# Windowed attention on one core: matmul order, separate buffers for x, folded sums of y, and four images in one turn of the loop

## The diff under test

The order of TensorE's work in a step is changed: the first transposes of x come ahead of the values, and the first scores of the next strip ahead of the transposes of P. x is loaded into two buffers in turn, three strips ahead, and the last strip of an image, for its statistics, into a buffer of its own at step 2; its statistics move from step 14 to step 13. GpSimd folds y's seven columns of sums into one, and TensorE reduces that with one matmul for each of the two sums, one step later. The next image's pivot is formed with a diagonal matrix, y's row forms leave the last step for step 1 of the next image, and the outer loop holds four images. The diff, cut to its core:

```diff
--- before.py
+++ after.py
@@ -49,6 +49,9 @@
 NCG = C // CG
 ROWS = 3 * C
 
+
+IMAGES_A_TURN = 4
+
...
-            xin = sbb("xin", [H, WS, C])
+            xin = [sbb(f"xin{u}", [H, WS, C]) for u in range(2)]
+            x_last_in = sbb("x_last_in", [H, WS, C])
...
+            y_fold = sbb("y_fold", [H, 2, C])
-            pivot_bc = sbb("pivot_bc", [C, 128])
+            pivot_new = sbb("pivot_new", [C, 1])
+            pivot_diag = sbb("pivot_diag", [C, C])
+            ones = sbb("ones", [C, H])
...
-            B_STAT, B_Y_SUMS, B_X_LAST = 2, 1, (1, 7)
+            B_STAT, B_Y_SUMS, B_X_LAST = 2, 2, (7, 2)
...
             def walk(eng, step):
                 def image(n, prev, ahead, last_ahead):
-                    first = 2 if prev else 4
+                    first = 4
...
                 image(0, False, True, True)
-                with eng.Fori(1, NI - 2) as n:
-                    image(n, True, True, True)
+                image(1, True, True, True)
+                with eng.Fori(0, (NI - 4) // IMAGES_A_TURN) as k:
+                    for i in range(IMAGES_A_TURN):
+                        image(IMAGES_A_TURN * k + i + 2, True, True, True)
                 image(NI - 2, True, True, False)
...
-                        if isinstance(j, int) and j >= NW - 2:
-                            load(xin, n + 2, j - (NW - 2), xin_loaded)
+                        u = (q + 1) % 2
+                        if isinstance(j, int) and j >= NW - 3:
+                            load(xin[u], n + 2, j - (NW - 3), xin_loaded[u])
                         else:
-                            load(xin, n + 1, j + 2, xin_loaded)
+                            load(xin[u], n + 1, j + 3, xin_loaded[u])
+                    if isinstance(j, int) and j == 2 and ahead:
+                        if not (isinstance(n, int) and n == 0):
+                            for half in range(2):
+                                sp.wait_ge(x_last_done[half], n)
+                        load(x_last_in, n + 1, NW - 1, x_last_loaded)
...
-                def sum_strip(t, u, n, first):
+                def fold_sums(n, part):
+
+                    if part == 0:
+                        pool.wait_ge(y_summed, 4 * NW * (n + 1))
+                        nc.gpsimd.tensor_tensor(y_acc[:, :, 0:3], y_acc[:, :, 0:3], y_acc[:, :, 3:6], ALU.add).then_inc(y_folded, 1)
+                        pool.wait_ge(y_folded, 4 * n + 1)
+                        nc.gpsimd.tensor_tensor(y_acc[:, :, 0], y_acc[:, :, 0], y_acc[:, :, 6], ALU.add).then_inc(y_folded, 1)
+                    else:
+                        pool.wait_ge(y_folded, 4 * n + 2)
+                        nc.gpsimd.tensor_tensor(y_acc[:, :, 0], y_acc[:, :, 0], y_acc[:, :, 1], ALU.add).then_inc(y_folded, 1)
+                        if not (isinstance(n, int) and n == 0):
+                            pool.wait_ge(y_sums_mm, n)
+                        pool.wait_ge(y_folded, 4 * n + 3)
+                        nc.gpsimd.tensor_tensor(y_fold[:, :, :], y_acc[:, :, 0], y_acc[:, :, 2], ALU.add).then_inc(y_folded, 1)
+
+                def sum_strip(t, u, n, first, between=None):
...
                         nc.gpsimd.tensor_tensor(y_dev[:, 1], y_dev[:, 0], y_dev[:, 0], ALU.mult).then_inc(y_summed, 1)
+                        if between is not None:
+                            power(between)
                         nc.gpsimd.tensor_tensor(y_acc[:, 0], y_acc[:, 0], y_dev[:, 0], ALU.add).then_inc(y_summed, 1)
...
                         subtract(t, i)
-                    if isinstance(j, int) and j == NW - 2:
-                        power(n + 1)
                     if prev:
                         if isinstance(j, int) and j == 0:
                             sum_strip(t - 1, 1 - u, n - 1, False)
+                            fold_sums(n - 1, 0)
                         else:
-                            sum_strip(t - 1, 1 - u, n, isinstance(j, int) and j == 1)
+                            if isinstance(j, int) and j == 1 and not (isinstance(n, int) and n == 0):
+                                fold_sums(n - 1, 1)
+                            sum_strip(t - 1, 1 - u, n, isinstance(j, int) and j == 1, n + 1 if isinstance(j, int) and j == NW - 2 else None)
...
                         evac_k(t + 1, 0, 1)
                     if prev:
                         evac_oT(t - 1, 1)
-                    if last:
+                    if last and more:
+                        pivot_out(n + 1)
+                    if isinstance(j, int) and j == 1 and not (isinstance(n, int) and n == 0):
+                        rows_out(n - 1)
+                    if last and not more:
                         rows_out(n)
-                        if more:
-                            pivot_out(n + 1)
+                    if ahead:
+                        evac_xT(t + NW + 1, ahead_of(n, j)[1], t + 2)
                     for i in range(NCH):
                         exponentials(t, i)
-                    if ahead:
-                        evac_xT(t + NW + 1, ahead_of(n, j)[1], t + 2)
                     if more:
                         evac_v(t + 1, 1 - u)
...
                     nc.vector.tensor_copy(stat_bc[:, :, :], stat[:, :, 1:2].broadcast_to([C, 3, 128])).then_inc(agg_copy, 1)
-                    nc.vector.tensor_tensor(pivot_bc[:, :], stat[:, 0, 0:1].broadcast_to([C, 128]),
-                                            pivot_add[:, :].broadcast_to([C, 128]), ALU.add).then_inc(agg_copy, 1)
+
+                def next_pivot(i):
+
+                    dve.wait_ge(norm_ready, i + 1)
+                    nc.vector.tensor_tensor(pivot_new[:, :], stat[:, 0, 0:1], pivot_add[:, :], ALU.add).then_inc(pivot_ready, 1)
+                    dve.wait_ge(pivot_ready, 2 * i + 1)
+                    nc.vector.tensor_scalar(pivot_diag[:, :], ident[0:C, 0:C], pivot_new[:, :], None, ALU.mult).then_inc(pivot_ready, 1)
 
...
                     if prev:
                         normalise_out(t - 1, 1)
+                    if end_near:
+                        channel_statistics(n + 1, (n + 2) * NW, ahead)
                     row_max(t, 1)
                     row_max(t, 2)
-                    if end_near and ahead:
+                    if isinstance(j, int) and j == NW - 3 and ahead:
                         x_statistics_last(n + 1)
                     if more:
                         for i in range(2):
                             move_queries(t + 1, i)
                     if end_near:
-                        channel_statistics(n + 1, (n + 2) * NW, ahead)
-                    if isinstance(j, int) and j == 1 and not (isinstance(n, int) and n == 0):
+                        channel_spread(n + 1)
+                    if isinstance(j, int) and j == 2 and not (isinstance(n, int) and n == 0):
                         y_moments(n - 1)
                     if more:
                         for i in range(2):
                             move_keys(t + 1, i)
                     if end_near:
-                        channel_spread(n + 1)
+                        group_variance(n + 1)
                     if more:
                         move_values(t + 1, 1 - u)
-                    if end_near:
-                        group_variance(n + 1)
                     if prev:
                         residual(t - 1, 1 - u, *before(n, j))
+                    if more:
+                        add_bias(t + 1, 0, 0 if last else kind_of(j + 1 if isinstance(j, int) else j))
                     if end_near:
                         scale_and_shift(n + 1)
+                        next_pivot(n + 1)
+                    if end_near if isinstance(n, int) and n == NI - 1 else last:
                         broadcast_y_statistics(n + 1)
                     if ahead:
                         move_xT(t + NW + 1, ahead_of(n, j)[1], t + 2)
-                    if more:
-                        add_bias(t + 1, 0, 0 if last else kind_of(j + 1 if isinstance(j, int) else j))
...
-                def transpose_x(n, j, t, b):
-
-                    pe.wait_ge(xin_loaded, xin_ahead(n, j))
+                def transpose_x(n, j, t, b, u):
+
+                    pe.wait_ge(xin_loaded[u], xin_ahead(n, j, u))
                     if b == 0:
                         after(pe, bias_added[0], t)
                     else:
                         for i in range(2):
                             after(pe, k_evac[1][i], t + 1)
                             after(pe, k_evac[2][i], t + 1)
-                    transpose_half(xin, B_X[b], b, xT_done[b])
-
-                def transpose_x_last(n, j, t):
-
-                    pe.wait_ge(xin_loaded, xin_ahead(n, j))
-                    after(pe, bias_added[0], t)
-                    transpose_half(xin, B_X_LAST[0], 0, x_last_done[0])
+                    transpose_half(xin[u], B_X[b], b, xT_done[b])
+
+                def transpose_x_last(n, t):
+
+                    pe.wait_ge(x_last_loaded, 16 * 2 * len(ROW_CUTS) * (n + 1))
```

(125 more changed lines are left out.)

## The computation

```python
# x: (32, 112, 112, 96) float32
# layer 0: shifted-window attention (7x7 windows, shift 3, 3 heads of 32)
#          on the group-normalised image (_gn: 32 groups of 3 channels, per image)
x = x + attention(_gn(x), qkv_w, qkv_b, proj_w, proj_b, bias_table)
    # x = roll(x, (-3, -3)); windows of 49 tokens
    # q, k, v = split(xw @ qkv_w + qkv_b); attn = softmax(q*scale @ k^T + bias + mask)
    # out = (attn @ v) @ proj_w + proj_b; roll back
# layer 1: depthwise 5x5 convolution as a gate, again on the group-normalised image
x = x + conv_gate(_gn(x), kernel, alpha, bias)
    # gate = conv(x)*alpha + bias; gate*x + x
```

## Where the time went without the edit

| what | value |
|---|---|
| median of 3 runs (lowest to highest) | 8602.24 us (8585.02 to 8626.39) |
| the profiled execution: its time / its span | 8593.54 us / 8591.7 us |
| PE, PEld busy | 7827.1 us (91%), 6522.7 us (76%) |
| DVE, ACT, POOL busy | 6169.5 us (72%), 5832.9 us (68%), 5262.5 us (61%) |
| stretch 150 to 6700 us (attention): PE busy | 6328.76 of 6550 us |
| the 28 matmuls of y's sums (line 1021), once an image | 2.46 us |
| from the start of one such group to the next image's | 3019.48 to 3225.64 us, 206.16 us |

### Its profile

One profiled execution on the slowest core, in us unless ns is written; L12 is line 12 of the kernel. 1 busy time (PEld: TensorE's weight loads), 2 busy tenths in 40 slices (PEclk: granted clock), 3 DMA queues, 4 the chain that ended last, 5 costly groups with the idle time before them and its releaser, 6 DMA issues. The chain is left out here.

```text
span 8591.7 us, 343377 instructions
## 1 busy us (share of the span) xinstructions
PE 7827.1 (91%) x115691; PEld 6522.7 (76%) x115691; DVE 6169.5 (72%) x11808; ACT 5832.9 (68%) x10835; POOL 5262.5 (61%) x4155
## 2 busy tenths in 40 slices
PE   7999999999999999999999999999999477778776
PEld 5877777777777777777777777777788467777776
DVE  6888887778777787878788888788788344444443
ACT  5666666666666666666666666666666488888886
POOL 4666666666666666666666666666667355555554
PEclk9999999999999999999999999999999799999998
DMA  4322222222222222222222222222232599998897
GB/s 128 81 77 76 77 76 76 74 74 77 75 76 74 77 77 74 75 78 76 78 78 75 78 76 78 76 78 78 75 80 65 141 200 201 197 196 194 193 196 165
DMA packets 1097646, 879.60 MB, mean 102 GB/s; under 512 B 958885, under 2 KB 981976, under 8 KB 1091844
## 3 DMA queue, kind: packets, MB, share of 16 engines
q1 hardware_dynamic: 1092868, 850.63, 40.8%
q0 software_dynamic: 3584, 13.69, 0.4%
HBM read 509.56 MB, written 355.49 MB: 101 GB/s over the span
## 5 line engine op out<-in xcount | busy, mean ns | idle before, releaser
L548 ACT ACTIVATE k_sb<-psum,b_keys 32x392 f32<-32x392 f32 x2048 | 1145.6, 582 | 1174.7 <-PE psum L936 1123.9
L1286 PE MATMUL psum<-z,band 128*64 128x112 f32 x24576 | 1392.5, 270 | 449.4 <-ACT z L1263 367.6
L1286 PEld LDWEIGHTS psum<-z,band 128*64 128x64 f32 x24576 | 1261.8, 143 | 580.1 <-ACT z L1263 485.8
L1263 ACT ACTIVATE z<-y_img,rows 128x116 f32<-128x116 f32 x3072 | 1484.4, 581 | 301.1 <-DMA y_img<-y_patch 226.9
L488 POOL TENSOR_TENSOR y_dev<-y_strip,pivot_row 112x672 f32<-112x672 f32 x480 | 773.8, 1612 | 1438.4 <-DVE y_strip L785 1438.4
L1295 POOL TENSOR_TENSOR y_img<-gated_z,y_img 128x464 f32<-128x464 f32 x512 | 957.7, 1897 | 872.3 <-DVE gated_z L1316 872.1
L456 POOL TENSOR_TENSOR t_sb<-t_sb,mx 113x441 f32<-113x441 f32 (+1 forms) x1536 | 1258.0, 845 | 348.5 <-DVE mx L754 348.4
L936 PE MATMUL psum<-k_sb,q_sb 96*49 96x147 f32 x16384 | 1362.7, 299 | 0.7 <-issue 0.3
L1316 DVE SCALAR_TENSOR_TENSOR gated_z<-psum,small,z 128x464 f32<-128x464 f32 x768 | 538.3, 701 | 996.6 <-PE psum L1286 993.2
L936 PEld LDWEIGHTS psum<-k_sb,q_sb 96*49 96x49 f32 x16384 | 994.1, 128 | 304.2 <-issue 293.0
L746 DVE TENSOR_TENSOR t_sb<-psum,bias_sb 113x441 f32<-113x441 f32 (+1 forms) x1536 | 856.5, 558 | 229.4 <-PE psum L936 227.5
(11 more groups left out here) (94 smaller groups left out, 12590.7 us busy)
## 6 DMA issues: line engine op xcount, KB each, us to landing
y_img<-y_patch SPq DMA_DIRECT2D x128, 1392.0 KB, 11.6
out<-y_img SPq DMA_DIRECT2D x512, 294.0 KB
xres<-in_x SPq DMA_DIRECT2D x485, 252.0 KB
xin<-in_x SPq DMA_DIRECT2D x470, 252.0 KB
y_patch<-y_strip SPq DMA_DIRECT2D x1152, 70.9 KB
y_patch<-y_strip SPq DMA_DIRECT2D x384, 73.5 KB
y_patch<-y_strip SPq DMA_DIRECT2D x288, 60.8 KB
xres<-in_x SPq DMA_DIRECT2D x485, 34.1 KB
```

The source lines that it names most:

```text
L548: nc.scalar.activation(dst, src, ACT.Identity, bias=shift).then_inc(k_evac[h][i], 1)
L1263: zz = nc.scalar.activation(z[g % 3][:, i, :], img[:, c, :], ACT.Identity, bias=rows[u][:, 2, c:c + 1], scale=rows[u][:, 1, c:c + 1])
L1286: mm = nc.tensor.matmul(conv_bank(g)[rows_, BLK * i + b0:BLK * i + b0 + OUTB], band[:, block, CG * g + i, rows_], z[g % 3][:, i, NWB * blo ...
```

## A guess before measuring

TensorE was taken to set the pace in the attention stage, its matmuls filling a strip's 11.70 us. Savings on turns, buffers, loop, y sums and clock made 555 us, less 100 for new waits: 8150 us, 7980 to 8400.

## On the chip

The edit saved 4.9% of the run time.

The changed kernel takes 8175.39 us (median of 4 runs, 8153.29 to 8178.35) against 8596.33 us before: a ratio of 0.9505, with a 95% interval of 0.9485 to 0.9524, or 421 us less. The forecast was 8150 us.

The account below looks back on a forecast made before the run.

Parts of the forecast that it names:

- Turns cost 0.09 us each, 0.36 us a strip, 185 us in all: Inside a strip, turns between full-width transposes and 64-column matmuls fall from eight to four, saving about 185 us over 512 strips.
- Separate buffers take away a wait of about 115 us: At an image's ends, TensorE's wait for x, about 115 us in the stage, nearly all goes with separate buffers.
- Four images in a turn give 55 us: At the loop's end, the wait called issue comes once an image; some 20 of these go, 55 us.
- The clock gives back 130 us: Attention stage's mean granted clock is 0.95 against 1.00 inside a strip, up to 330 us; 130 counted back.
- 100 us are lost to new waits: Taken off for VectorE's load, four more GpSimd additions an image and the statistics' serial chain across engines: 100 us.
- The y sums give 70 us, from 28 matmuls to 2: TensorE's y sums shrink from 28 matmuls, 2.46 us, to 2, saving 70 us.
- VectorE would be close to its limit, at 10.14 of 11.34 us: Inside a strip, VectorE would be at 10.14 of 11.34 us, one reason for the 100 us taken off.
- The way to slower: Earlier scores make TensorE wait on VectorE and ScalarE, say 0.8 us a strip, clock drops: 8750 us; slower given 0.06.

## Afterwards

### Why the prediction was right, and where its sum was not

The forecast of 8150 us (7980 to 8400) held: 8175 us were measured. The parts were of the right kind, but most had the wrong size, and one was wrong in how it adds up with another; that the sum came so near is in part luck.

**The main cause.** Most of the 421 us come from two parts of the change that need each other: an order of TensorE's work with four turns less in a strip between transposes and 64-column matmuls, and loads of x that start one strip earlier into a second buffer. With the order put back alone, the changed kernel took 8401 us, 225 more. With the loads started one strip later, it took 8619 us, 443 more and all of the gain. And the order alone, put into the kernel before, took 8636 us, 0.6% slower than without it. The reason is in the traces: the new order shortens the time in which a single buffer can be refilled from 8.75 to 6.1 us. In four to five strips of an image the DMA queue has stores to issue ahead of the load of x, so that TensorE gets x only some 8 us after the buffer came free, about 3.3 us after that load was issued. A load that starts a strip earlier has time for that. With the order alone TensorE was idle for 394 of 5,000 us, against 177 before, about what the order saves; with late loads the mean granted clock fell as well, from 0.97 to 0.94.

- *Turns cost 0.09 us each, 0.36 us a strip, 185 us in all.* The kind was right, the size too small: only the leaving of a group of transposes was counted. Entering costs as well, and an undisturbed strip went from 11.70 to 11.11 us, 0.59 us for four turns. The Trainium skill, in "TensorEngine Tiling (Array Packing)", section Tiling Modes, says that a change of tiling mode drains TensorE; the trace agrees in that each turn costs time, 0.15 us here; that this is a drain, no run shows. Over 512 strips 0.59 us would be 302; measured were 225, as not every strip is undisturbed: ten strips in a row took 113.83 us, 11.38 each.
- *Separate buffers take away a wait of about 115 us.* This was the step that failed in its reasoning. It took the wait that the trace of before showed as all that the buffers are worth, and added it to the turns as if they were independent. Without the early loads the wait for x was 200 us in 5,000, and the lower clock, by 0.03 of the stage, cost nearly as much again; they are worth 443 us, because the faster strip no longer leaves time for a load that is issued behind the stores.
- *Four images in a turn give 55 us.* The wait at the loop's end was sized rightly (57 us by the waits of the run with one image in a turn), but with the clock that falls behind it the loop is worth 133 us.
- *The clock gives back 130 us.* The stage's mean granted clock rose from 0.95 to 0.97, about 120 us of 6,120. It seems no gain of its own but to come with the waits that went: with one image in a turn of the loop, 18 more waits at its end went with 0.96 in place of 0.97. It does not follow every wait: with the order alone the clock stayed at 0.95 for all its waits for x.
- *100 us are lost to new waits.* They came, at about twice the size and for a reason that was not named: GpSimd's power on the next image's variance was placed between two passes over a strip, some 5 us after its input was there, and VectorE's next step was held for 3.10 us while GpSimd added. With the power ahead of the strip's sums alone the kernel took 7977 us, 198 less than the change as made. The order does not cause this wait: with the order put back it was still 166.1 us in 5,000.
- *The y sums give 70 us, from 28 matmuls to 2.* The 28 are records of the trace, two for each of 14 matmuls. TensorE's group for them went from 28 records in 2.46 us to four in 0.42 us, 65 us over 32 images by that; no run took this part by itself.
- *VectorE would be close to its limit, at 10.14 of 11.34 us.* It is at 10.29 of 11.11 us in an undisturbed strip, and TensorE had no gap there.
- *The way to slower: the scores come earlier, and TensorE waits for queries and keys.* It did not come: TensorE waited 4.7 us in 5,000 for keys. The order alone did make the kernel slower, but by waiting for x.

So the sum came out near because the errors offset each other, which is luck: turns and loop were undersized, and the new wait too. Terms measured by undoing a part (225, 443, 133, against 198 lost) don't add up to 421, since parts share the same waits and the same clock.

### What to carry to other kernels

Before a faster order is added up, look for the load whose window it shortens: the time from the last read of a buffer to its next use is the budget, and a load that does not wait in the trace can be one that just fits. What counts against it is not the transfer alone but also what stands ahead of it in the queue's list. A short operation in a chain across engines should stand ahead of the long ones on its engine, not between them. And where TensorE is the limit, a wait can cost more than its own length: it was followed by slower matmuls at the loop's end and at the images' ends here, though not everywhere.

### What was not expected of the hardware

A VectorE operation on 96 x 2 elements took 3.10 us while GpSimd ran two additions back to back, and 1.35 us while it ran one subtraction; each time it ended within 0.02 us of GpSimd's end, and it takes 0.16 us by itself. The Trainium skill, in "SBUF — State Buffer", section "SBUF: two separate sides", describes the port pair that VectorE and GpSimd share as an exclusive lock for a whole instruction; the trace agrees for the 1.35 us. In the 3.10 us, which is the median of this operation in the changed kernel, VectorE did not get in between two instructions of GpSimd that followed each other without a gap; where 0.08 us lay between two of them, at the end of the 1.35 us, it did.
